# Attention stage with plain queries and keys instead of a product of their weights, and its work ordered by tile

## What was changed

Stage A computes queries and keys themselves. wq_hi and wq_lo are cut from W_qk directly (row half e of block c holds head e*4+c; blocks 0 to 3 are queries, 4 to 7 keys), with no transposes and no products of weights. The count of z matmuls stays 24 a group. z has two buffers, the second in the space of wup, whose load moves behind stage A. The scores of a tile are 16 matmuls, 64 deep, 64 wide and of 64 columns, on two row halves and two column halves; they lie in one pair of banks that all tiles share. The work of four tiles is spread: one tile's scores, then a turn, an output turn, two heads of z, a head sum and a projection of other tiles. x is loaded ahead of W_qk, x of group g+2 is turned in group g, and a few matmuls that nobody reads run on TensorE at the start.

```diff
@@ sync
+        load_x(0)
         sp.dma_start(wqk, w_qk).then_inc(s["ld_wqk"], 16)
-        load_x(0)
...
         for g in range(5):
             context(g)
         sp.wait_ge(s["iota_ok"], 1)
+        sp.dma_start(wup[:, :].rearrange("p (e f) -> p e f", e=E), ro_up.rearrange("e h f -> h e f")).then_inc(s["ld_wup"], 16)
@@ scalar, at the start
-        act.wait_ge(s["wqkT_ps"], 1)
-        act.activation(wqkT[:, 0:4, :], bank[0][:, :].rearrange("p (a b) -> p a b", a=4), ACT.Copy).then_inc(s["wqkT_ok"], 1)
-        act.activation(wqkT[:, 4:8, :], bank[1][:, :].rearrange("p (a b) -> p a b", a=4), ACT.Copy).then_inc(s["wqkT_ok"], 1)
...
-            act.activation(pairw_hi[:, a:H:2, :], bank[2 + a][:, :].rearrange("p (a b) -> p a b", a=4),
-                           ACT.Copy, scale=DQ ** -0.5).then_inc(s["pw_ok"], 1)
+        act.activation(xT_hi[:, :], bank[7][:, :], ACT.Copy).then_inc(s["xhi_ok"], 1)
+        act.wait_ge(s["ld_wqk"], 16)
+        for w in range(2):
+            for e in range(2):
+                act.activation(wq_cut[0][:, w, :, e, :], wqk_cut[:, w, :, e, :], ACT.Copy,
+                               scale=DQ ** -0.5 if w == 0 else 1.0).then_inc(s["wq_ok"], 1)
@@ vector, at the start
+        dve.wait_ge(s["xhi_ok"], 1)
+        tt(xT_lo[:, :], bank[7][:, :], xT_hi[:, :], ALU.subtract).then_inc(s["xlo_ok"], 1)
+        for w in range(2):
+            for e in range(2):
+                dve.wait_ge(s["wq_ok"], 2 * w + e + 1)
+                stt(wq_cut[1][:, w, :, e, :], wqk_cut[:, w, :, e, :], DQ ** -0.5 if w == 0 else 1.0, wq_cut[0][:, w, :, e, :],
+                    ALU.mult, ALU.subtract).then_inc(s["wqlo_ok"], 1)
@@ tensor, at the start
+        warm(6)
+        x_turn(0)
+        warm(5)
+        for h in range(H):
+            if h % 4 == 0:
+                pe.wait_ge(s["wqlo_ok"], 2 + h // 2)
+            z_mm(0, h)
+            if h == 3:
+                x_turn(1)
@@ tensor, scores
-        def scores(g, q, k):
-            pe.wait_ge(s["res_ok"], GT * g + k + 1)
-            for a in range(2):
-                c = slice(k * P + a * S, k * P + a * S + S)
-                m = mm(bank[k][a * S:(a + 1) * S, :], xTp[q][:, c], z[:, :, c], start=True, stop=True)
+        def scores(g, k):
+            if k == 0:
+                pe.wait_ge(s["z_ok"], H * g + H)
+            if g > 0 or k > 0:
+                pe.wait_ge(s["read_ok"], GT * g + k)
+            zg = z[g % 2]
+            for c in range(H // 2):
+                for e in range(2):
+                    for a in range(2):
+                        r, t = slice(e * DQ, (e + 1) * DQ), slice(k * P + a * S, k * P + a * S + S)
+                        m = mm(bank[e][a * S:(a + 1) * S, c * S:(c + 1) * S], zg[r, c, t], zg[r, H // 2 + c, t],
+                               start=True, stop=True)
@@ tensor, the new order of a group (guards of the first and last group cut)
+            scores(g, 0)
+                prob_turn(g - 1, 3)
+                out_turn(g - 1, 2)
+            values(g)
+                z_mm(g + 1, 0)
+                z_mm(g + 1, 1)
+                heads(g - 1, 3)
+                proj(g - 1, 2)
+            scores(g, 1)
+            prob_turn(g, 0)
+                out_turn(g - 1, 3)
+                z_mm(g + 1, 2)
+                z_mm(g + 1, 3)
+            heads(g, 0)
+                proj(g - 1, 3)
+            scores(g, 2)
+            prob_turn(g, 1)
+            out_turn(g, 0)
+                z_mm(g + 1, 4)
+                z_mm(g + 1, 5)
+                x_turn(g + 2)
+            heads(g, 1)
+            proj(g, 0)
+            scores(g, 3)
+            prob_turn(g, 2)
+            out_turn(g, 1)
+                z_mm(g + 1, 6)
+                z_mm(g + 1, 7)
+            heads(g, 2)
+            proj(g, 1)
@@ vector
+            if not first:
+                head_out(g - 1, 2, ast)
             scores(g, 0, ast)
             if not first:
-                residual(g - 1, GT - 1)
+                residual(g - 1, 2)
+                head_out(g - 1, 3, ast)
             scores(g, 1, ast)
+            if not first:
+                residual(g - 1, 3)
+            head_out(g, 0, ast)
             scores(g, 2, ast)
```

More of the change, by code:

```diff
@@ L71, in sem @@
         return es.enter_context(nc.semaphore(name))
-    bank = [es.enter_context(nc.psum_tensor(f"bank{n}", [P, 512], F32)) for n in range(8)]
+    pair = es.enter_context(nc.psum_tensor("pair", [P, 2, 512], F32))
+    bank = [pair[:, n, :] for n in range(2)]
+    bank += [es.enter_context(nc.psum_tensor(f"bank{n}", [P, 512], F32)) for n in range(2, 8)]
     x_tok = x.rearrange("(t a) s d -> (a s) t d", a=2)
@@ L98, in decoder_layer @@
     wo = sb("wo", [P, D])
-    pairw_hi = sb("pairw_hi", [P, H, D], F32R)
-    pairw_lo = sb("pairw_lo", [P, H, D], F32R)
+    wq_hi = sb("wq_hi", [P, H, D], F32R)
+    wq_lo = sb("wq_lo", [P, H, D], F32R)
     xT_hi = sb("xT_hi", [P, W], F32R)
@@ L119, in decoder_layer @@
     zbuf = sb("zbuf", [P, max(H * W, NT * ROW)])
-    z = zbuf[:, 0:H * W].rearrange("p (h w) -> p h w", h=H)
+    z = [a[:, 0:H * W].rearrange("p (h w) -> p h w", h=H) for a in (zbuf, wup)]
     tk1 = zbuf[:, 0:NT * ROW].rearrange("p (t r) -> p t r", r=ROW)
@@ L124, in decoder_layer @@
     wqk = prob[:, 0:2, :].rearrange("p a b -> p (a b)")
-    wqkT = prob[:, 2:4, :].rearrange("p a (b c) -> p (a b) c", c=P)
+    wqk_cut = wqk.rearrange("p (w e c d) -> p w c e d", w=2, e=2, c=H // 2)
+    wq_cut = [w[:, :, :].rearrange("p (w c) (e d) -> p w c e d", w=2, e=2) for w in (wq_hi, wq_lo)]
     negmax = sb("negmax", [P, GT, H])
@@ L139, in decoder_layer @@
     x1T = sb("x1T", [P, W])
-    hankel = x1T[0:S, :].rearrange("p (h s) -> p h s", h=H)
+    hankel = probT[0:S, :].rearrange("p (h s) -> p h s", h=H)
     xTp = [xT, x1T]
@@ L223, in decoder_layer @@
     names = """ld_tok ld_wqk ld_conv ld_hank hank_ps bias_ok qzero_ok ld_attn ld_small ld_gw ld_wup ld_wdn ld_sh st_cpad cpad_ok
-    const_p const_v wqkT_ps wqkT_ok pw_ps pw_ok gwT_ps gw_ok vsteps xT_ps xT_ok xhi_ok xlo_ok
-    pwlo_ok z_ps z_ok s_ps v_ps v_ok logit_ok exp_ok pT_ps pT_ok av_ps o_ok oT_ps oT_ok pr_ps
+    const_p const_v wq_ok read_ok gwT_ps gw_ok vsteps xT_ps xT_ok xhi_ok xlo_ok
+    wqlo_ok z_ps z_ok s_ps v_ps v_ok logit_ok exp_ok pT_ps pT_ok av_ps o_ok oT_ps oT_ok pr_ps
     res_ok stat_ok mv_ok lnv_ok rstd_ok x1_ok asteps cs_ok x1T_ps x1T_ok cT_ps cT_ok g_ps
@@ L358, in x_lo, with bias_in @@
             pool.wait_ge(s["xhi_ok"], g + 1)
-            if not (isinstance(g, int) and g == 0):
-                pool.wait_ge(s["z_ps"], H * g)
+            pool.wait_ge(s["z_ps"], H * g)
             pool.wait_ge(s["xT_ok"], g + 1)
             pool.tensor_tensor(xT_lo[:, :], xTp[q][:, :], xT_hi[:, :], ALU.subtract).then_inc(s["xlo_ok"], 1)
+        def bias_in(g):
+            r = g4(g * GT) if not isinstance(g, int) else slice(g * GT, g * GT + GT)
+            pool.wait_ge(s["ld_attn"], 16 * 3)
+            pool.wait_ge(s["xT_ps"], g + 1)
+            pool.tensor_tensor(tok[:, r, :], tok[:, r, :], bout[:, :].unsqueeze(1).broadcast_to([P, GT, D]), ALU.add)\
+                .then_inc(s["tokb_ok"], 1)
         st(pool.memset(ident[:, :], 0.0))
@@ L393, in _ @@
         st(pool.iota(tkr[:, :, :].bitcast(I32)[:, :, DEST], [[1, NT]], base=0, channel_multiplier=NT))
+        bias_in(0)
+        x_lo(1, 1)
+        bias_in(1)
         st(pool.memset(prefill[:, :, :], 0.0))
@@ L396, in _ @@
                   channel_multiplier=1).then_inc(s["pre_ok"], 1)
[L398 to L406, removed]
         for q in range(2):
@@ L410, in _ @@
             for n in range(2):
+                bias_in(2 * i + n)
                 x_lo(2 * i + n, n)
-                bias_in(2 * i + n)
         def weighted(g):
@@ L449, in _, with x_hi, x_evac, z_evac @@
     def _(act):
-        def x_hi(g):
+        def x_hi(g, q):
+            act.wait_ge(s["xT_ok"], g + 1)
+            act.wait_ge(s["z_ps"], H * g)
+            act.activation(xT_hi[:, :], xTp[q][:, :], ACT.Copy).then_inc(s["xhi_ok"], 1)
+        def x_evac(g, q):
             act.wait_ge(s["xT_ps"], g + 1)
[L453 to L458, removed]
             act.activation(xTp[q][:, :], bank[7][:, :], ACT.Copy).then_inc(s["xT_ok"], 1)
-        def z_evac(g, h):
+        def z_evac(g, h, q):
             act.wait_ge(s["z_ps"], H * g + h + 1)
-            if h == 0 and not (isinstance(g, int) and g == 0):
-                act.wait_ge(s["s_ps"], GT * g)
-            act.activation(z[:, h, :], bank[4 + h % 2][:, :], ACT.Copy).then_inc(s["z_ok"], 1)
+            act.activation(z[q][:, h, :], bank[4 + h % 2][:, :], ACT.Copy).then_inc(s["z_ok"], 1)
         def exps(g, k):
@@ L533, in maxima, with group_a @@
                                scale=row[:, NH + h:NH + h + 1], bias=row[:, h:h + 1]).then_inc(s["rh_ok"], 1)
-        def group_a(g, q, more, first=False, front=False):
-            v_evac(g, first)
+        def group_a(g, q, more, turn=True, first=False, front=False):
+            if more:
```

(257 more changed lines are left out.)

9 lines of the change are left out of this document (3 added, 6 removed).

## What the kernel has to compute

```python
qk = x @ W_qk                      # x: 64 x 64 x 128, W_qk: 128 x 1024
q, k = jnp.split(qk, 2, axis=-1)   # 8 heads, 64 deep each
dots = jnp.einsum('bhid,bhjd->bhij', q, k) * SCALE
attn = jax.nn.softmax(dots + bias[None], axis=-1)
out = jnp.einsum('bhij,bhjd->bhid', attn, v)     # v = x @ W_v, 16 deep
return out @ W_out + b_out         # then x = layernorm(x + this)
```

## The kernel as it stood

| | before |
|---|---|
| median of three runs | 568.19 us |
| profiled execution, its time | 566.11 us |
| its span | 564.4 us |
| TensorE busy (PE) | 509.4 us, 90% |
| weight loads (PEld) | 376.6 us |
| VectorE busy (DVE) | 303.6 us |
| ScalarE busy (ACT) | 274.8 us |
| GpSimd busy (POOL) | 178.9 us |
| chain that ended last | PE 81%, issue 6%, ACT 4%, DMA 4%, DVE 2% |
| 90 to 100 us: PE, DVE, ACT busy | 9.68, 6.55, 7.20 us |
| 100 to 110 us: PE, DVE, ACT busy | 10.00, 8.97, 7.16 us |
| 160 to 170 us: PE, DVE, ACT busy | 6.59, 7.12, 6.96 us |

### Profiler output for the unedited kernel

One profiled execution on the slowest core, in us unless ns is written; L12 is line 12 of the kernel. 1 busy time (PEld: TensorE's weight loads), 2 busy tenths in 40 slices (PEclk: granted clock), 3 DMA queues, 4 the chain that ended last, 5 costly groups with the idle time before them and its releaser, 6 DMA issues.

```text
span 564.4 us, 13460 instructions
## 1 busy us (share of the span) xinstructions
PE 509.4 (90%) x4261; PEld 376.6 (67%) x4262; DVE 303.6 (54%) x971; ACT 274.8 (49%) x616; POOL 178.9 (32%) x195
## 2 busy tenths in 40 slices
PE   4999999999969999969898479599999999999984
PEld 3576567666656666645554367368999999999821
DVE  2468767877784568944646116003444455444345
ACT  3567667766666988843526242131222233332325
POOL 4341110111000011146156633700455555555500
PEclk9999999999998999975558869979999999999998
DMA  4399800000000111111011201210222222222177
GB/s 113 100 220 213 268 1 1 1 1 2 1 20 20 28 50 40 39 58 52 6 58 52 68 32 30 80 44 0 63 67 70 66 66 67 66 69 64 45 235 212
DMA packets 48041, 37.91 MB, mean 67 GB/s; under 512 B 5488, under 2 KB 41344, under 8 KB 48000
## 3 DMA queue, kind: packets, MB, share of 16 engines
q1 hardware_dynamic: 43216, 28.17, 20.0%
q0 software_dynamic: 4352, 8.99, 4.5%
q10 hardware_dynamic: 432, 0.20, 0.1%
HBM read 19.37 MB, written 16.40 MB: 63 GB/s over the span
## 4 chain that ended last, share of the span: by engine, by line
PE 81%; issue 6%; ACT 4%; DMA 4%; DVE 2%; another core or an unknown queue 1%; SPq 0%; POOL 0%; ACTq 0%; POOLq 0%; DVEq 0%
PE bank L1112 12%; PE bank L1102 12%; PE bank L1057 6%; PE bank L813 4%; PE bank L1048 4%; PE bank L788 4%; PE bank L981 4%; PE bank L965 3%; PE bank L961 3%; PE bank L840 3%; PE bank L831 3%; DMA wdn<-routed 3%; PE bank L790 3%; PE bank L789 3%; PE bank L998 2%
## 5 line engine op out<-in xcount | busy, mean ns | idle before, releaser
L444 POOL DMA_INDIRECT routed<-zbuf x72 | 74.6, 1036 | 93.6 <-DVE zbuf L1497 65.6
L724 ACT ACTIVATE prob<-bank 128x512 f32<-128x512 f32 x72 | 43.0, 597 | 108.8 <-PE bank L1102 107.1
L1112 PE MATMUL bank<-wdn,prob 128*128 x576 | 79.6, 281 | 0.3 <-issue 0.3
L1102 PE MATMUL bank<-cT,prob 128*128 128x128 f32 x576 | 77.6, 278 | 0.5 <-DVE cT L1484 0.4
L1102 PEld LDWEIGHTS bank<-cT,prob 128*128 128x128 f32 x576 | 69.9, 191 | 2.0 <-issue 1.1
L1112 PEld LDWEIGHTS bank<-wdn,prob 128*128 128x128 f32 x576 | 69.8, 191 | 1.4 <-issue 0.4
L1491 DVE COPY prob<-wup 128x512 f32 x72 | 30.8, 428 | 45.3 <-issue 22.7
L466 ACT ACTIVATE zbuf<-bank 128x512 f32<-128x512 f32 x64 | 38.2, 597 | 21.9 <-PE bank L790 19.8
L419 POOL TENSOR_TENSOR hlw<-hst,lnw 128x512 f32<-128x512 f32 x8 | 10.4, 1301 | 101.0 <-ACT hst L641 101.0
L1497 DVE TENSOR_SCALAR zbuf<-bank,zbuf 128x128 f32<-128x128 f32 x72 | 25.3, 351 | 29.5 <-PE bank L1112 14.9
L428 POOL DMA_INDIRECT slots<-tkr,slot x32 | 31.6, 987 | 26.9 <-DVE slot L1394 17.3
(11 more groups left out here) (233 smaller groups left out, 982.2 us busy)
## 6 DMA issues: line engine op xcount, KB each, us to landing
slots<-x2T SPq DMA_DIRECT2D x8, 585.0 KB, 12.3
zbuf<-slots SPq DMA_DIRECT2D x72, 65.0 KB
tkr<-in_x SPq DMA_DIRECT2D x8, 256.0 KB, 2.8
wup<-in_L_ffn_routed_up SPq DMA_DIRECT2D x1, 2048.0 KB, 13.9
cs<-in_ctx SPq DMA_DIRECT2D x8, 256.0 KB, 2.8
zbuf<-tkr SPq DMA_DIRECT2D x8, 256.0 KB
wup<-routed SPq DMA_DIRECT2D x8, 256.0 KB, 3.1
wdn<-routed SPq DMA_DIRECT2D x8, 256.0 KB, 3.7
```

The costliest lines, as they stand in the source:

```text
L444: pool.indirect_dma_start(routed, bass.IndirectOffsetOnAxis(ap=xr[n][:, :].bitcast(I32)[:, DEST:DEST + 1], axis=0), yr[n % 4][:, :], None) ...
L724: act.activation(hT[:, n % 2, :], bank[2 + n % 2][:, :], ACT.Gelu).then_inc(s["hT_ok"], 1)
L1102: m = mm(bank[2 + n % 2][:, c * P:(c + 1) * P], wst[:, n % 2, c * P:(c + 1) * P], xrT[:, n % 2, :], start=True, stop=True)
L1112: m = mm(bank[6 + n % 2][:, 0:D], hT[:, n % 2, c * P:(c + 1) * P], wdn[:, bass.ds(e * (FC * D) + c * D, D)], start=(c == 0), stop=(c == FC ...
```

## Measured

Run time went up by 3.2%.

The changed kernel takes 586.53 us (median of 10 runs) beside 568.6 us of the kernel before on the same chip: ratio 1.0315, 95% interval 1.0273 to 1.0356. It is slower by 3.2%. The prediction was 559.7 us.

A forecast was written before the change was run, and what follows sets the result against it. TensorE was taken to bound stage A, with VectorE next; 568.2 less 5.5 (start) and 3.5 (order), plus 0.5 (last group and tail), gave 559.7 us, range 551 to 567.

The forecast's parts named there:

- The start: Weight path from W_qk's landing to the first z: first z at about 8 us instead of 14.41, 5.5 us saved.
- The scores: Stage A's 16 small matmuls a tile: bound by being issued and loaded, 1.0 us a tile, no gain from half the depth.
- The aside: Scores in stage A: if the array's four quarters run at once, a tile takes 0.6 us and the kernel 550 us.
- TensorE's own work in a group: Stage A: about 17.2 us of a group's 18.23; z, turns, sums and projections stay as many.
- The order: Stage A, other tiles' work between chain links: half of 1.0 us of waits goes, 0.5 us a group, 3.5 us in 7 groups.
- VectorE follows with 15.5 us in 20: Stage A: VectorE is next after TensorE, about 15.5 us in 20, so a group can't fall much below 15.5.
- The last group and the tail: End of stage A: no z to fill with and one more tile in the tail, 0.5 us lost.
- The load of wup: Load of 2 MB moved behind stage A: has over 10 us of slack in stage B.

## Looking back

### Why the prediction was wrong

**The main cause.** The order of TensorE's work was changed, and VectorE and ScalarE, each of which takes its instructions in the order of its program, were left with orders that wait for TensorE's latest result before they deliver an earlier one. VectorE does a tile's residual (it needs the projection that TensorE issued last) ahead of the next tile's head sum (already there), and ScalarE does an exponential that waits for VectorE ahead of two copies of z that are ready. TensorE waits for both, and a group of stage A goes from 18.23 to 20.23 us, which makes 11 of the 21.6 us between the two profiled executions. With both orders mended and TensorE's program untouched, a group takes 18.12 us and the kernel is at 1.0029 (0.9999 to 1.0058) of the kernel before, where the change stands at 1.0315 (1.0273 to 1.0356; on another chip, each beside the kernel before). With either of the two mended alone it stays at 1.02. With ScalarE's alone the wait taken away comes back at the other place and a group takes 20.1 us; with VectorE's alone the wait for ScalarE grows from 0.97 to 1.84 us, and in the profiled execution four of six groups, which begin at half clock behind that wait, take 20.6 us, one that does not takes 19.1.

**The start: the z matmuls (z now holds queries and keys) at about 8 us instead of 14.41, 5.5 us saved.** The first z started at 7.65, 6.8 us earlier. But the first scores start only 2.4 us earlier. TensorE waits for x of group 1 until 12.00, the next z for ScalarE's copy until 13.9, and the clock, full from 7.65, is half at 14.75, after these waits (z matmuls 0.43 us apart instead of 0.23), so that the bias matmul (16.16 to 18.16) and three heads of z run at 1.2 GHz. The step put 0.9 us on what lies beside the weight path; it took 4.4.

**The scores: issue-bound, 1.0 us a tile, no gain.** They took 0.63 us. The 16 matmuls of stage B that this was taken from lie on two of the four quarters of the array and take 66 ns each; here all four quarters are used, and 16 matmuls go at 39 ns each. The aside, that a tile could take 0.6 us, was right on the price and wrong on its worth (550 us). The Trainium skill (TensorEngine Tiling (Array Packing), Tiling Modes) has the array, in its 64x64 mode, as four tiles that work independently. The 39 ns agree with it. The Trainium skill (the same page, Restrictions and Gotchas) says that different row tiles can't access one PSUM bank at the same time. By that rule the scores need the pair of banks that the change gives them. No run here tried them in one bank; but the 16 of stage B write from both row halves into one bank, so the bank may be behind their 66 ns as well as the quarters, and no run separates the two.

**TensorE's own work in a group: it was to stay at about 17.2 us.** It is about 16.4: in the kernel with both orders mended a tile's share takes 3.73 us where nothing waits, four of them 14.9, and values 1.1 and the turn of x 0.4 come on top. The scores give 1.6 back, and the projections take 0.5: each of the four is 0.42 us from start to start between a head sum and scores, where before two were 0.22, one 0.31 and one 0.42. So this term was not far off, and a somewhat longer or shorter one would have mattered little: 1.6 us more of it, with the wide scores put back into the changed kernel, moved the group by 0.38.

**The order: half of 1.0 us of waits gone, 0.5 us a group saved.** This is the step that failed. The waits went to 20.23 - 16.4 = 3.8 us, of which the profile names 2.9: 0.42, 0.36 and 1.17 for VectorE and 0.97 for ScalarE. The 1.0 us was perhaps too much to begin with: from 45 to 150 us, nearly six groups, the profile of the kernel before names 1.7 us of waits, 0.3 a group. The chain was not followed in the new program: from the start of one projection to the next (93.57 to 98.30, 4.73 us) lie the residual (starts 0.64 after), its three instructions and the head sum until 95.57, the output turn at 95.63, and 2.67 us of TensorE's next z, turn of x, head sum and projection. It closes on itself, and its length, not anyone's busy time, is the period. The four links of a group are 4.36, 4.73, 5.10 and 6.04 us; the last holds the values and the wait for ScalarE. "VectorE follows with 15.5 us in 20" was right as a share and told nothing of this, and the floor drawn from it was misread: 15.5 us in 20 are 14.1 in a group of 18.23. (Even a floor of 15.5 us would give some 544 us by the prediction's own terms, and not 550.)

**The last group and the tail: 0.5 us lost.** It was 3.5 us, as the last two tiles go through the same chain with nothing to fill it, with waits of 1.81 and 1.46 us before the output turn; ahead of the first of these VectorE also does 2.1 us of stage B's work, from 180.81. And it was 3.3 us more in the first group of stage B, which starts at half clock: the granted clock is 0.55 from 190 to 200 us; the kernel before, whose stage B starts at 174.68, had 0.76 from 170 to 180 and 1.00 from 180 to 190. Group 0, which the prediction took for an ordinary one, lost another 4.7 us (22.29 instead of 17.59), with waits of 2.20 and 1.41 us on empty pipelines and half clock behind them. Not all of this belongs to the change: the kernel with the same orders and wide scores took 18.77 us for group 0 in its profiled execution, without the wait of 2.20. The sum in the traces: -2.4 + 4.7 + 10.95 + 3.5 + 3.3 + 1.6 = 21.6 us.

**The load of wup** behind stage A cost nothing that can be seen, as said.

Why mending both orders gives no more than the time of before: that profiled execution, beside the one of the kernel before, starts its first scores 3.4 us ahead (20.79) and those of the last group 6.2 ahead (145.15); it starts stage B at 170.31, 4.4 us ahead, and the second group of stage B at 184.83, 1.0 us ahead. So the tail takes 1.85 us of its lead and the first group of stage B 3.36, with half clock (granted 0.60 from 170 to 180 us): both losses are still there with the orders mended. Beside the changed kernel it gains 21.0 us up to that point, of which 13.0 in the six middle groups, 5.4 in group 0, 1.6 in the tail and 1.1 at the start; how much of group 0 and the start is owed to the orders is not shown. From 184.83 on it takes 385.2 us where the kernel before takes 378.6, in work that the change leaves as it was; the kernel before is itself 7 us slower on this chip than on the first, and where is not known.

### What to carry to other kernels

When the order of one engine's work is changed, write down for each in-order engine what it waits for first, and ask whether something is ready behind it; the period is the longest closed chain, to be summed link by link from the rows, and busy shares don't show it. Two engines that each hold back the same consumer have to be mended together: taken one by one, the mends left ratios of 1.0234 (1.0119 to 1.0348) and 1.0226 (1.0084 to 1.0369), neither of which can be told from 1.0315, and both together left 1.0029. A cheaper matmul is worth little while its engine waits elsewhere: of 1.6 us a group, 0.38 showed.

### What the runs showed of the hardware

Small fp32 matmuls of 64 rows, 64 columns of weights and 64 moving columns, dealt round the four quarters of the array, take 0.63 us for 16, weights included; the 16 of stage B that use two quarters and one bank, with only 33 columns, take 1.05 us.

A projection between matmuls of other shapes takes 0.42 us from start to start instead of 0.22 between ones of its own shape. The kernel before has both:

```profile
81.60 0.49 PE L802 MATMUL bank<-wo,oT 128*128 128x128 f32 x2
82.02 1.94 PE L813 MATMUL bank<-zbuf,x1T 128*64 128x512 f32 x8
...
89.46 0.39 PE L802 MATMUL bank<-wo,oT 128*128 128x128 f32 x2
89.68 0.60 PE L831 MATMUL bank<-ident,prob 128*128 128x128 f32 x4
```

The Trainium skill (TensorEngine Tiling (Array Packing), Key Properties) says that a change of tiling mode drains the engine; the trace agrees, with 0.2 us as the price in this place.

VectorE's layernorm of four tiles takes 1.98 us in the changed kernel, where it took 1.11:

```profile
97.53 1.98 DVE L1224 TENSOR_SCALAR tkr<-res,mv,rstd 128x128 f32 x4
...
97.98 1.19 POOL L370 TENSOR_TENSOR tkr<-tkr,bout 128x512 f32 x1 [11.39 <-PE bank L765]
```

GpSimd now adds the output bias just then, since x is turned elsewhere in the group; one of the four instructions takes up to 1.22 us instead of 0.34 (the median). The Trainium skill (SBUF — State Buffer, Who interferes with whom) has a port pair that VectorE and GpSimd share, held for a whole instruction, and names tensor_scalar among those that can take it; the trace agrees. By the timeline it makes the wait of 1.17 us at 101.17 longer than the other two: the residual behind it starts 1.45 us after its projection, where it is about 0.65 otherwise. But it isn't the main cause: the kernel with both orders mended has the same collision (2.05 us) and takes 18.12 us a group.
